# Attention with an exact row maximum: maximum units of 1024 keys in two banks, one head's scores per bank

**Profile.** One profiled execution on the slowest core, in us unless ns is written; L12 is line 12 of the kernel. 1 busy time (PEld: TensorE's weight loads), 2 busy tenths in 40 slices (PEclk: granted clock), 3 DMA queues, 4 the chain that ended last, 5 costly groups with the idle time before them and its releaser, 6 DMA issues.

```text
span 1217.5 us, 24639 instructions
## 1 busy us (share of the span) xinstructions
PE 1070.6 (88%) x6468; PEld 475.7 (39%) x6469; DVE 914.6 (75%) x2499; ACT 691.4 (57%) x1069; POOL 356.3 (29%) x755
## 2 busy tenths in 40 slices
PE   3589999999999999899999989999984399999970
PEld 1022222222333333233332222232233399999960
DVE  3578888888888889688888868888737366666656
ACT  1016666666666766566666656666762255555534
POOL 5001101011333433233332222332235233333335
PEclk8559999999999999899999989999985599999985
DMA  4740111102012011101202010110020344444436
GB/s 117 173 157 1 40 37 40 40 12 65 6 45 77 13 45 40 44 5 44 70 11 44 7 44 7 42 46 8 18 67 13 108 154 158 160 156 162 157 119 174
DMA packets 65444, 83.02 MB, mean 68 GB/s; under 512 B 11984, under 2 KB 46544, under 8 KB 64208
## 3 DMA queue, kind: packets, MB, share of 16 engines
q1 hardware_dynamic: 59424, 72.39, 20.8%
q0 software_dynamic: 4496, 9.52, 2.4%
q10 hardware_dynamic: 1440, 0.14, 0.1%
HBM read 39.31 MB, written 18.43 MB: 47 GB/s over the span
## 4 chain that ended last, share of the span: by engine, by line
PE 79%; DVE 9%; issue 3%; DMA 3%; SPq 2%; POOL 2%; ACT 0%; POOLq 0%; DVEq 0%; ACTq 0%
PE block_ps L412 22%; PE acc L437 20%; PE score L426 15%; PE score L594 10%; DVE block_max L802 6%; PE block_ps L602 3%; PE acc L602 2%; PE misc L445 1%; PE misc L403 1%; DMA k_mem<-k_dram 1%; POOL sum_scale L1310 1%; DMA ctx_all<-in_xT 1%; PE misc L454 0%; PE misc L419 0%; PE misc L404 0%
## 5 line engine op out<-in xcount | busy, mean ns | idle before, releaser
L802 DVE TENSOR_REDUCE block_max<-block_ps 128x1 f32<-128x512 f32 x1024 | 664.6, 683 | 141.4 <-PE block_ps L412 129.4
L695 ACT ACTIVATE probs<-score 128x1024 f32<-128x1024 f32 x512 | 502.4, 1022 | 302.4 <-PE score L426 301.9
L412 PE MATMUL block_ps<-k_mem,q_mem 72*128 72x512 bf16 x1024 | 392.5, 400 | 46.9 <-DMA k_mem<-k_dram 23.4
L426 PE MATMUL score<-q_mem,k_mem 75*128 75x512 bf16 x1024 | 308.3, 383 | 0.3 <-ACT probs L695 0.2
L437 PE MATMUL acc<-probs,v_grp 128*9 128x512 f32 x2048 | 272.0, 603 | 0.4 <-ACT probs L695 0.4
L412 PEld LDWEIGHTS block_ps<-k_mem,q_mem 72*128 72x128 bf16 x1024 | 95.6, 99 | 448.4 <-DVE block_max L802 406.6
L426 PEld LDWEIGHTS score<-q_mem,k_mem 75*128 75x128 bf16 x1024 | 100.8, 99 | 81.1 <-ACT probs L695 6.5
L594 PE MATMUL score<-xT_s,k_mem 128*128 128x128 f32 x960 | 122.3, 279 | 4.2 <-DVE xT_s L1045 2.0
L594 PEld LDWEIGHTS score<-xT_s,k_mem 128*128 128x128 f32 x960 | 114.8, 195 | 7.0 <-ACT k_mem L723 6.3
L1295 POOL DMA_INDIRECT y_disp<-y_s,dest_s x72 | 68.6, 953 | 156.8 <-DVE y_s L1064 132.3
L728 ACT ACTIVATE probs<-score,k_mem 128x128 f32<-128x128 f32 x192 | 54.7, 368 | 71.1 <-PE score L594 71.1
(11 more groups left out here) (243 smaller groups left out, 901.6 us busy)
## 6 DMA issues: line engine op xcount, KB each, us to landing
k_mem<-wb SPq DMA_DIRECT2D x48, 324.0 KB
q_mem<-q_dram SPq DMA_DIRECT2D x32, 288.0 KB
k_mem<-k_dram SPq DMA_DIRECT2D x48, 192.0 KB
q_mem<-wb SPq DMA_DIRECT2D x24, 324.0 KB
x_s<-x_disp SPq DMA_DIRECT2D x72, 65.0 KB
ctx_all<-y_disp SPq DMA_DIRECT2D x16, 256.0 KB, 4.1
q_dram<-parts SPq DMA_DIRECT2D x18, 128.0 KB, 2.4
k_dram<-parts SPq DMA_DIRECT2D x18, 128.0 KB, 2.3
```

The source lines that it names most:

```text
L412: nc.tensor.matmul(block_ps[n][:, :], q_rows[slot][0:ROWS, half, q:q + P], k_rows[slot][0:ROWS, h, n * HALF:(n + 1) * HALF], start=True, s ...
L426: ins = nc.tensor.matmul(score[pr][:, hh, :], k_rows[slot][:, h, kt * P:(kt + 1) * P], q_rows[slot][:, half, h * HALF:(h + 1) * HALF], sta ...
L695: nc.scalar.activation(probs[:, kt % 2, 2 * pr:2 * pr + 2, :], score[pr][:, :, :], ACT.Exp, scale=SCALE).then_inc(exp_done[pr], 1)
L802: nc.vector.tensor_reduce(block_max[:, odd, i % 2, i // 2:i // 2 + 1], block_ps[i % 2][:, :], AX.X, ALU.max).then_inc(s["max_done"], 1)
```

**Timings so far.**

| what | number |
|---|---|
| time, median of 3 | 1218.0 us |
| the profiled execution | 1219.33 us, span 1217.5 us |
| TensorE, VectorE, ScalarE busy over the span | 1070.6, 914.6, 691.4 us |
| stretch 300 to 600 us: TensorE, VectorE, ScalarE busy | 294.62, 259.72, 197.60 us, clock 0.98 |
| stretch 300 to 600 us: weight load of L412 waits for VectorE's L802 | 134.7 us in 249 waits |
| stretch 300 to 600 us: L802 waits for L412 | 34.8 us in 84 waits |
| stretch 300 to 600 us: matmuls of projection and epilogue, L403 + L404 + L445 + L454 | 7.9 + 4.4 + 6.6 + 4.6 us |
| L802, reduction of 128 x 512, whole span | x1024, 683 ns each |
| share of the chain that ended last: PE, DVE | 79%, 9% |

**Computes.**

```python
x = _layernorm(x + attention(x))        # x: 4 x 1024 x 128, 16 heads of width 8
x = _layernorm(x + ffn(x))              # 8 experts, the best 2 for each token

# attention
scores = jnp.einsum('bhqd,bhkd->bhqk', q, k) / jnp.sqrt(jnp.float32(HEAD))
attn = jax.nn.softmax(scores, axis=-1)
ctx = jnp.einsum('bhqk,bhkd->bhqd', attn, v)
...
# ffn, for each expert e
h = jax.nn.silu(xt @ W1[e] + b1[e]) * (xt @ W2[e] + b2[e])
y = y + (h @ W3[e] + b3[e]) * cw[:, e:e + 1]
```

**Modification.** A maximum block becomes 128 queries by 1024 keys: two matmuls fill the two banks of a tile `blk[i % 2]`, and one VectorE instruction reduces both, so a step has two blocks and no join is left; GpSimd reads `block_max` itself. The scores give their two-bank tiles away: each head has one bank, heads 0 and 2 the bank `score[0]`, heads 1 and 3 `score[1]`, and each head has an exponential of its own. TensorE's order in a step becomes: scores of heads 0 and 1, block, scores of head 2, `weigh`, scores of head 3, block, and then the projection or epilogue. Other users of the banks only take new names (left out here).

```diff
-MAX_BLOCKS = GH * (HALF // P) * 2
+MAX_BLOCKS = GH * (HALF // P)
...
-        score = [ps(f"score{n}", [P, 2, HALF]) for n in range(2)]
-        block_ps = [ps(f"block_ps{n}", [P, HALF]) for n in range(2)]
+        blk = [ps(f"blk{n}", [P, 2, HALF]) for n in range(2)]
+        score = [ps(f"score{n}", [P, HALF]) for n in range(2)]
...
             def max_block(u, slot, half, i):
-                r, n = i // 2, i % 2
-                h, q = r // 4, r * P
+                h, q = i // 4, i * P
                 pe.wait_ge(s["max_done"], u * MAX_BLOCKS + i + 1)
-                nc.tensor.matmul(block_ps[n][:, :], q_rows[slot][0:ROWS, half, q:q + P],
-                                 k_rows[slot][0:ROWS, h, n * HALF:(n + 1) * HALF],
-                                 start=True, stop=True).then_inc(s["max_ready"], 1)
+                for n in range(2):
+                    ins = nc.tensor.matmul(blk[i % 2][:, n, :], q_rows[slot][0:ROWS, half, q:q + P],
+                                           k_rows[slot][0:ROWS, h, n * HALF:(n + 1) * HALF], start=True, stop=True)
+                ins.then_inc(s["max_ready"], 1)
...
-            def scores(u, kt, pr, slot, half):
-                pe.wait_ge(exp_done[pr], u * KT + kt + 1)
-                for hh in range(2):
-                    h = 2 * pr + hh
-                    ins = nc.tensor.matmul(score[pr][:, hh, :], k_rows[slot][:, h, kt * P:(kt + 1) * P],
-                                           q_rows[slot][:, half, h * HALF:(h + 1) * HALF], start=True, stop=True)
-                ins.then_inc(score_ready[pr], 1)
+            def scores(u, kt, h, slot, half):
+                pe.wait_ge(exp_done[h % 2], (u * KT + kt) * 2 + h // 2 + 1)
+                nc.tensor.matmul(score[h % 2][:, :], k_rows[slot][:, h, kt * P:(kt + 1) * P],
+                                 q_rows[slot][:, half, h * HALF:(h + 1) * HALF], start=True,
+                                 stop=True).then_inc(score_ready[h % 2], 1)
...
-                        max_blocks(block_plan[kt][:1])
                         if kt == 0:
                             pe.wait_ge(s["max_rows"], (u + 1) * 16)
                         scores(u, kt, 0, slot, half)
-                        max_blocks(block_plan[kt][1:2])
                         scores(u, kt, 1, slot, half)
+                        max_blocks(block_plan[kt][:1])
                         if kt == 1 and epi and not (first and uu == 0):
                             epi_ranks(e - 1, (uu - 1) % 4, misc, e)
-                        max_blocks(block_plan[kt][2:3])
+                        scores(u, kt, 2, slot, half)
                         ...
                         if kt > 0:
                             weigh(u, kt - 1, slot)
                         ...
-                        max_blocks(block_plan[kt][3:])
+                        scores(u, kt, 3, slot, half)
+                        max_blocks(block_plan[kt][1:])
...
-                        for pr in range(2):
+                        for h in range(GH):
...
-                            nc.scalar.activation(probs[:, kt % 2, 2 * pr:2 * pr + 2, :], score[pr][:, :, :],
-                                                 ACT.Exp, scale=SCALE).then_inc(exp_done[pr], 1)
+                            nc.scalar.activation(probs[:, kt % 2, h, :], score[h % 2][:, :],
+                                                 ACT.Exp, scale=SCALE).then_inc(exp_done[h % 2], 1)
...
-                nc.vector.tensor_reduce(block_max[:, odd, i % 2, i // 2:i // 2 + 1], block_ps[i % 2][:, :], AX.X,
+                nc.vector.tensor_reduce(block_max[:, odd, i:i + 1], blk[i % 2][:, :, :].rearrange("p n k -> p (n k)"), AX.X,
                                         ALU.max).then_inc(s["max_done"], 1)
-            def join_max(u, odd):
-
-                dve.wait_ge(s["max_done"], (u + 1) * MAX_BLOCKS + 2)
-                nc.vector.tensor_tensor(row_max[:, :], block_max[:, odd, 0, :], block_max[:, odd, 1, :],
-                                        ALU.max).then_inc(s["max_steps"], 1)
```

More of the change, by code:

```diff
@@ L104, in build @@
         ctx_all = sb("ctx_all", [P, 2, GROUPS, S])
-        block_max = sb("block_max", [P, 2, 2, 16])
-        row_max = sb("row_max", [P, 16])
+        block_max = sb("block_max", [P, 2, 16])
         max_cut = sb("max_cut", [P, PARTS, 16], BF16)
@@ L219, in build @@
         PART_STEPS, PARTS_DMAS, ROWS_DMAS = 4, 2 * PARTS, 2 + PARTS
-        NORM_STEPS, LN_STEPS, ROUTE_STEPS, CHOOSE_STEPS, PLACE_STEPS, MAX_STEPS = 2, 3, 4, 4, 7, 6
+        NORM_STEPS, LN_STEPS, ROUTE_STEPS, CHOOSE_STEPS, PLACE_STEPS, MAX_STEPS = 2, 3, 4, 4, 7, 5
         FREE = PLACE_STEPS - 1
@@ L231, in build @@
         LAST = 4 * (MACROS - LAG)
-        last_banks = [[score[n // 2][:, n % 2, :] for n in range(4)], [block_ps[0], block_ps[1], acc, misc]]
+        last_banks = [[blk[n // 2][:, n % 2, :] for n in range(4)], [score[0], score[1], acc, misc]]
         rounds = [[(LAST + 4 * n + rr, rr, last_banks[n][rr]) for rr in range(4)] for n in range(2)]
@@ L316, in macro @@
                 if rows:
-                    sp.wait_ge(score_ready[1], (4 * m + 2) * KT)
+                    sp.wait_ge(score_ready[1], (4 * m + 2) * KT * 2)
                     load_rows(2 * m + 2, 0, m + LEAD if proj else 2 * B)
@@ L326, in macro @@
                     load_max(4 * m + 4, 0, 0)
-                    sp.wait_ge(score_ready[1], (4 * m + 4) * KT)
+                    sp.wait_ge(score_ready[1], (4 * m + 4) * KT * 2)
                     load_rows(2 * m + 3, 1, m + LEAD if proj else 2 * B)
@@ L434, in weigh @@
                 for pr in range(2):
-                    pe.wait_ge(exp_done[pr], u * KT + kt + 2)
+                    pe.wait_ge(exp_done[pr], (u * KT + kt + 1) * 2 + 1)
                 for h in range(GH):
@@ L473, in project_first @@
             def project_first(it):
-                q_bank, k_bank, v_bank = score[it % 2][:, 0, :], score[it % 2][:, 1, :], (misc, block_ps[0])[it % 2]
+                q_bank, k_bank, v_bank = blk[it % 2][:, 0, :], blk[it % 2][:, 1, :], (misc, score[0])[it % 2]
                 if it >= 2:
@@ L553, in _ @@
             epi_ranks(LAST - 1, 3, misc, LAST)
-            pe.wait_ge(exp_done[0], 4 * MACROS * KT + 1)
-            pe.wait_ge(exp_done[1], 4 * MACROS * KT + 1)
+            pe.wait_ge(exp_done[0], 4 * MACROS * KT * 2 + 1)
+            pe.wait_ge(exp_done[1], 4 * MACROS * KT * 2 + 1)
             pe.wait_ge(s["ctx_ready"], 4 * MACROS + 1)
@@ L580, in _ @@
             pe.wait_ge(s["place_steps"], TILES * PLACE_STEPS + FREE)
-            xp = [misc, block_ps[0]]
-            yp = [acc, block_ps[1]]
+            xp = [misc, score[0]]
+            yp = [acc, score[1]]
             def rows_T(j, k):
@@ L593, in up @@
                         w = w1_s[:, k % 2, c * P:(c + 1) * P] if n == 0 else wb_s[k][:, c * P:(c + 1) * P]
-                        ins = nc.tensor.matmul(score[k % 2][:, n, c * P:(c + 1) * P], w, xT_s[:, k % 2, :],
+                        ins = nc.tensor.matmul(blk[k % 2][:, n, c * P:(c + 1) * P], w, xT_s[:, k % 2, :],
                                                start=True, stop=True)
@@ L675, in _ @@
                 for n, bias in enumerate((bias_q, bias_k)):
-                    nc.scalar.activation(qk_first[it % 2][:, n, :], score[it % 2][:, n, :], ACT.Identity,
+                    nc.scalar.activation(qk_first[it % 2][:, n, :], blk[it % 2][:, n, :], ACT.Identity,
                                          scale=scales[:, n:n + 1], bias=bias[:, :]).then_inc(s["qk_kept"], 4)
@@ L686, in macro @@
                             x1_T(e, uu, misc)
-                        for pr in range(2):
-                            if kt == 2 and pr == 1 and proj:
+                        for h in range(GH):
+                            if kt == 2 and h == 2 and proj:
                                 act.wait_ge(s["part_steps"], p * PART_STEPS)
@@ L691, in macro @@
                             n = u * KT + kt
-                            act.wait_ge(score_ready[pr], n + 1)
-                            if not (opening and uu == 0 and kt < 2):
+                            act.wait_ge(score_ready[h % 2], n * 2 + h // 2 + 1)
+                            if h == 0 and not (opening and uu == 0 and kt < 2):
                                 act.wait_ge(s["pv_done"], n - 1)
-                            nc.scalar.activation(probs[:, kt % 2, 2 * pr:2 * pr + 2, :], score[pr][:, :, :],
-                                                 ACT.Exp, scale=SCALE).then_inc(exp_done[pr], 1)
+                            nc.scalar.activation(probs[:, kt % 2, h, :], score[h % 2][:, :],
+                                                 ACT.Exp, scale=SCALE).then_inc(exp_done[h % 2], 1)
                         if kt == 0 and not (opening and uu == 0):
@@ L727, in step @@
                 for c in range(FC):
-                    nc.scalar.activation(gate_s[:, k % 2, c, :], score[k % 2][:, 0, c * P:(c + 1) * P], ACT.Silu,
```

(32 more changed lines are left out.)

**Estimate beforehand.** Attention was taken to set the time, bound after the change by a ring between TensorE and ScalarE: 20 us more over 256 steps, 5 lost at the end, 3 gained in the opening, given as 1238 us, range 1185 to 1268.

**Outcome.** Run time went up by 13.5%.

The changed kernel takes 1382.15 us (median of four runs) against 1217.53 us: a ratio of 1.135, 95% interval 1.130 to 1.140. It is far slower, and slower than the whole range of the prediction.

What follows compares the result with a forecast made beforehand.

Steps and rivals of the forecast that it cites:

- The side: Whole kernel: slower than before, chance 0.59, against faster 0.28 and within 0.5% 0.13.
- the ring between TensorE and ScalarE: Attention step: head 2's scores need the bank head 0's exponential reads; scores, weighing, block and exponential make 3.03 us.
- The old ring: Attention step before: two VectorE reductions, third block, weighing, next block, 3.06 us; the change breaks it, reduction then 1.2 us.
- Projection and epilogue lie inside this ring: Attention step: their matmuls, 23.5 us in 300 us, add about 0.25 us a step, most expected to show.
- 256 steps of 3.2 us: All attention: each step 0.08 us longer than the 3.12 us before, 20 us more in total.
- the last two: End of attention: steps without blocks lose some 5 us to the shorter exponentials.
- The opening: Start of attention: the opening blocks gain 3 us.

**Why the prediction was wrong.**

The prediction said 1238 us (1185 to 1268); the kernel took 1382.15 us against 1217.53. The side was right, and the ring between TensorE and ScalarE that it gave as the reason is there, but it can be no more than about a fifth of the loss. The main cause wasn't in the prediction: in the units with an epilogue TensorE waits for the routing of the epilogue, and runs at half its clock for some us behind the wait. Moving three small things to other places of the programs, TensorE's rank matmuls, VectorE's last routing part that they depend on, and VectorE's place step that the projection waits for, with tiles, banks and exponentials as changed, brought 1382.15 us to 1252.37 us, 129.8 of the 164.6 us; 34 us are left for the ring and all else.

- *The old ring, two reductions of VectorE, then a block and the weighing of TensorE, breaks.* Right. VectorE's reduction of 1024 keys took 1219 ns (estimate: 1.2 us), and VectorE's waits for blocks rose from 129.4 to 319.9 us, and to 174.0 us with the waits for the routing moved away: it no longer sets the pace. The Trainium skill (page "VectorE: DVE Perf Modes", section "The TRN2 errata — SBUF-src ops pay a fixed extra latency per instruction") gives 120 cycles and, without a perf mode, one for each element for a read of PSUM, an estimate of 1.19 us at 0.96 GHz; the trace is 2% above it.
- *A new ring, in which the scores of head 2 wait for the exponential of head 0, takes 3.03 us a step.* Right for a step that holds nothing else: it is 3.03 us from scores to scores. A whole unit without epilogue took 26.5 us, 3.31 us a step. With the exponentials cut to half their columns (597 to 384 ns) the bare step fell to 2.82 us and the kernel without the waits from 1252.4 to 1204.2 us.
- *Projection and epilogue lie inside this ring and cost their matmuls, about 0.25 us a step, of which most shows.* This step failed. They were counted as TensorE work and sized by their matmuls; TensorE's waits for the other engines were put at nothing. But the epilogue is a chain over four engines, and TensorE's part of it waits where the program puts it. Before, VectorE's third routing part stood behind the third block of step 0, with 683 ns to a reduction, and TensorE's rank matmuls behind the scores of all heads and two blocks of step 1; the rank matmuls' weight loads waited 5.5 us in all, 20 times, for GpSimd's choice. After, the same part stands behind a second reduction of 1.22 us, and the rank matmuls ahead of the scores of head 2: their weight loads wait 55.5 us in the same part of attention, and over the run TensorE's matmuls stand idle for 45.1 us in 23 waits. The projection had the same: VectorE's place step now comes behind the second long reduction of step 1, while TensorE's projection stands right behind the matmuls of that block, 18.5 us of idle time in 11 waits. The matmuls alone were too small a size even without these waits: in a unit without epilogue the step with the projection took 3.70 us and the next, in which ScalarE copies its result between two exponentials, 4.08 us.
- *The clock was left out.* In the changed kernel a wait of 2.03 us was followed by some 7 us at half the clock, and the clock over 320 to 620 us was 0.82, with both waits removed 0.98, as before the change. The two waits sum up to 63.6 us of idle matmuls; the order of instructions cost 129.8. In the kernel before, with nothing but the rank matmuls put earlier, 30.5 us of waits cost 53.2 us and the clock went to 0.94. So about half of these losses is not in the waits themselves; what the rows show behind them is the lower clock. That the clock makes up all of that half is not shown, as no run has the waits without it. The Trainium skill (page "TensorE: Matmul & The Clock Gate", section "What's actually happening") states these two levels, 1.2 GHz when idle or cold and 2.4 GHz; the trace agrees, with 0.50 and 1.00 in its rows.
- *256 steps of 3.2 us, 0.08 us more than before.* The pace before was read from one stretch of 100 us, 3.12 us; over all 31 distances between context copies a step took 792.1 / 248 = 3.19 us. Without the waits the changed kernel needs 832.2 / 248 = 3.36 us, so the ring with what lies in it costs 0.16 us a step where 0.08 was forecast. Of these 40.1 us, 30.2 lie in the 19 distances with a projection and 9.0 in the last two, where the blocks run out and 5 were forecast (47.2 us for 38.2 before). The opening gained 3.4 us, as forecast (3). The terms as written, 1218 + 20 + 5 - 3, add up to 1240 us and not 1238.

That instructions of a queue wait for the one ahead of them is also the Trainium skill's (page "PSUM — Partial Sum Buffer", section "Engine vs sequencer instructions": matmuls start and complete in program order, the queues of ScalarE, VectorE and GpSimd are strict FIFO); the trace agrees, with ScalarE idle for 1.95 us behind TensorE's 2.03 us wait for a rank matmul of 8 columns.

**What to carry to other kernels.**

When work units of an in-order engine are made larger, go through every small instruction that stands between them and ask which engine waits for it: here what stood behind 0.68 us of work came to stand behind 1.22 us, and its consumer stood earlier than before. That a group shows almost no wait in the old profile (5.5 us here) is no evidence that it has slack. Price an idle gap of TensorE with the clock rows behind such a gap, not with its own length alone.

**What was not expected of the hardware.**

What was not expected is how much the clock takes back after a short wait. In the changed kernel TensorE's matmuls were idle for 2.03 us up to 745.79 us, the granted clock was 0.50 from 748 to 752 us although TensorE was busy all the time, and 1.00 from 754 us on. The kernel before has far more waiting in sum, 406.6 us of weight loads for VectorE's reductions in 729 waits, but over the run only 11.6 us of it left the matmuls idle, and its clock is 0.98 from 320 to 620 us. Two of these idle times, 3.38 and 3.26 us long, lie in attention; behind the first, which ended at 495.55 us, the clock was 0.50 from 496 to 504 us. So the profile before already showed the price of a gap.
